# Splitting a per-group elementwise step into four parts placed apart, and a maximum into four pieces, in a six-stage image and token kernel

## Chip, cores and metric

One core of a Trainium2 chip. The metric is the device time of one execution of the whole program in microseconds (us); before the change it is 775.2 us, the median of 3 runs (773.73 to 776.05).

## What is computed

The input `x` is 32 images of 64 channels and 16x16 pixels, float32. Six residual stages follow each other:

```python
x = x + conv_gate_0(group_norm(x))        # max and mean over one axis, 5x5 taps, sigmoid gate
x = x + conv_gate_1(group_norm(x))        # three gated branches b1, b2, b3, mixed below
t = tokens(x)                             # (32, 256, 64)
t = t + windowed_attention(layer_norm(t)) # "l2": gates summed over a window of 16
t = t + experts_0(layer_norm(t))          # top 2 of 8 experts, 64 -> 256 -> 64, GELU
t = t + causal_attention(layer_norm(t))   # "l3": running softmax over the images
t = t + experts_1(layer_norm(t))
```

The second stage is where the change is. With `xn` the normalized input, each branch has a gate that depends on two of the three axes; the gate over rows needs, for every channel and row, the maximum and the mean over the 16 columns. The branches are mixed with softmax weights that depend on the channel:

```python
x_out  = (b1 + b2 + b3) / 3
wts    = softmax(conv1d(mean(x_out)))              # three weights per image and channel
result = x + wts[0] * b1 + wts[1] * b2 + wts[2] * b3
```

## The kernel before

The program is written engine by engine, with the order of every engine's instructions given by hand and semaphores between them. Nothing is planned by a tool: an engine works through its own list and stops where a semaphore is short.

**Convolution stages** (up to about 90 us). `X` holds all pixels on chip: 128 partitions are two images of 64 channels, and 16 such pairs (`BP`) lie behind each other, each of 256 pixels. VectorE (`dve`) does the sums of group norm (`group_norm`), the reductions and the gates, TensorE (`pe`) the sums over channels and the tap convolutions (`conv`, L741), ScalarE (`act`) the tanh of the gates and half of `xn`, POOL (GpSimd) the powers for reciprocal square roots. In the second stage VectorE takes the maximum over the 16 columns of all maps at once (L1087, `zmax`, name `hcmax` in the semaphore's numbering), right behind the variance `var1`; then come four small `bn` steps, the column input `zcw` (L1103), from which TensorE computes the first of the two gate convolutions, half of `xn` (L1105), and the row input `zhc` (L1114), which uses `zmax` and feeds the second gate convolution.

**The last maps.** The residual sum of the second stage is done for two pairs of images at a time, in eight groups (`last_maps(g)` on VectorE, L1177 to L1190). A group is five instructions: the sum of the two gates (L1181), times `xn` (L1183), added to `X` (L1185), and two that add the third branch, one for each pair (L1188). Each waits for the one ahead. When a group is done, TensorE turns it from channels to tokens (four transposes, L825), and ScalarE copies the result to `T` (L587), from which the token stages read.

**Token stages.** The work is cut into slots, named A and B and numbered by `k`: (A, -2), (B, -2), (A, -1), (B, -1), (A, 0), (B, 0), and so on to (A, 16). Each slot does the eight experts of one layer for one pair of images (`main`), the attention of another pair (`att`, "l2" or "l3"), the routing of a third (`prep`), and the ends of earlier ones (`fin`, `tail`). The first four have no experts yet: they are the fill, where one engine waits for the next and TensorE runs matmuls without use between the others (`idle_matmuls`). `slots(t)` of every engine gives its order in a slot:

- VectorE: `norm_apply`, the ends of the last attention, `multiply(0)`, `low_half` for the attention and the routing, **the group of last maps**, `project_sum`, `multiply(1)`, `route_first` (L1336 to L1325), `score`, `route_second`, `norm_tokens`, `multiply(2)`, `end`, `gates`, `norm_stats`, `norm_variance`, `gates_end`, `gated` or `exponentials`, `multiply(3)`. A `multiply` (L1228) scales the output of one pair of experts: it waits for TensorE's second matmuls (`mm2`, L882) of that pair. In the fill (`early`) the norm steps come ahead of `multiply(0)`.
- TensorE: `mm1` (L836, L837) and `mm2` (L882) of the experts; between them, in the first quarter `windows` and `route_turn`, in the second the transposes of tokens (`turn`, L927) and `project` (L938), in the third `route` (L963) and `end_sum` (L902, which reuses the bank that `route_first` reads and so waits for it). The `mm2` of a slot's third pair is its last work in the slot; that of the fourth pair is done in the next.
- ScalarE: the GELUs (L602) and the small functions between them.

Two tables say where the groups are. On VectorE group g is done within slot `MAPS_AT[g]`. On TensorE and ScalarE the transposes and the copy of group g stand at the head of slot `TURN_AT[g]`, ahead of everything else in it:

```python
MAPS_AT = (("A", -2), ("B", -2), ("B", -1), ("A", 0), ("B", 0), ("A", 1), ("B", 1), ("A", 2))
TURN_AT = (("A", -2), ("A", -1), ("A", 0), ("B", 0), ("A", 1), ("B", 1), ("A", 2), ("B", 2))
```

Group 0 is done before the slots begin. TensorE's wait ahead of the transposes, the same before and after the change, is for the group's last instruction on VectorE:

```python
pe.wait_ge(conv_v, CONV_V[f"x2_{2 * g + 1}"])
```

Of the kernel before, what the change touches and what calls it, by code (L numbers as in the profile page):

```python
# [29 lines left out]
ALU = mybir.AluOpType  # L30
ACT = mybir.ActivationFunctionType
AX = mybir.AxisListType

P = 128
B, C, H, W = 32, 64, 16, 16
HW = H * W
BP = B // 2
# [13 lines left out]
XG = 4  # L51
# [44 lines left out]
def build(nc, x, consts, sel_img, sel_pair, scal, taps, hw_rows, ws, w2a, w2b, b1, b2, out):  # L96
    with ExitStack() as ctx:
# [31 lines left out]
        X = sb("X", [P, BP, HW])  # L129
        xn = sb("xn", [P, BP, HW])  # L130
# [6 lines left out]
        zmax = sb("zmax", [P, BP, W])  # L137
# [122 lines left out]
        def part(ap, g):  # L260
            return ap[:, g * XG:(g + 1) * XG, :].rearrange("p b (h w) -> p b h w", w=W)
# [5 lines left out]
        def rows_of(ap, lo, hi):  # L267
            return bc(ap[:, lo:hi, :].unsqueeze(2), [P, hi - lo, H, W])

        def cols_of(ap, lo, hi):  # L270
            return bc(ap[:, lo:hi, :].unsqueeze(3), [P, hi - lo, H, W])

        def maps_of(ap, lo=None, hi=None):
            return (ap if lo is None else ap[:, lo:hi, :]).rearrange("p b (h w) -> p b h w", w=W)
# [7 lines left out]
        def number(table, *names):  # L282
            for n in names:
                table[n] = len(table) + 1
# [6 lines left out]
               "zs0", "zm0", "zss0", "zms0", "rh", "g0r", "g0m", "g01")  # L291
        for g in range(NG):
            number(CONV_V, f"xa_{g}", f"x1_{g}", *[f"st1_{b}" for b in range(g * XG, g * XG + XG)])
        number(CONV_V, "cwg0", "cwg1", "mean1", "dev1", "sq1", "m21", "cw1", "var1", "hcmax", "bns", "bnm", "bnb", "bnh",
               "zcm", "shift", "zcw", *[f"xn_{b}" for b in range(BP // 2)], "zhm0", "zhm", "zhc",
               *[f"zhw_{g}" for g in range(NG)], "gcw", "pw0", "ps0",
               *[f"zhw_{g}" for g in range(NG, 2 * NG)],
               "ghc", "pw1", "ps1", "pa", "ghw", "ghh", "ghl", *[f"gx_{b}" for b in range(BP)],
# [710 lines left out]
        def _(dve):  # L1009
            own = Steps(dve, conv_v)  # L1010

            def v(name):

                dve.wait_ge(conv_v, CONV_V[name])
# [69 lines left out]
                own.did(dve.tensor_tensor(tmpw[:], tmpw[:], bc(g0m[:].unsqueeze(1), [P, 2, BP, W]), ALU.subtract))  # L1084

            group_norm("1", gate_means)
            own.did(dve.tensor_reduce(zmax[:], X[:].rearrange("p b (h w) -> p b h w", w=W), AX.X, ALU.max))  # L1087

            dve.wait_ge(conv_p, CONV_P["bnr"])
            own.did(dve.tensor_tensor(bn[:, :, 0], bn[:, :, 1], bn[:, :, 3], ALU.mult))  # L1090
# [6 lines left out]

            mb2, rb2 = (bc(a[:].unsqueeze(1).unsqueeze(3), [P, 2, BP, W]) for a in (mean, rstd))
            own.did(dve.tensor_tensor(tmpw[:], tmpw[:], mb2, ALU.subtract))
            dve.wait_ge(conv_p, CONV_P["rstd1"])  # L1100
            own.did(dve.scalar_tensor_tensor(shift[:], mean[:], -1.0, rstd[:], ALU.mult, ALU.mult))
            v("zcm")
# [2 lines left out]
                own.did(dve.tensor_scalar(xn[:, bp, :], X[:, bp, :], mean[:, bp:bp + 1], rstd[:, bp:bp + 1],  # L1105
                                          ALU.subtract, ALU.mult))

            v("hcmax")
            v("zcw")
            own.did(dve.tensor_tensor(tmpw[:, 0], zmax[:], mb, ALU.subtract))  # L1110
            dve.wait_ge(conv_t, CONV_T["wsum1"])
            own.did(dve.tensor_tensor(tmpw[:, 1], ps[:, 7, 0:BP * H].rearrange("p (b h) -> p b h", b=BP), mb, ALU.subtract))
# [61 lines left out]
            own.did(dve.tensor_tensor(ghc[:], ghc[:], bc(logit[:, 1, :].unsqueeze(2), [P, BP, H]), ALU.mult))  # L1174
            v("ahc")

            def last_maps(g):  # L1177

                lo, hi = 2 * g, 2 * g + 2
                both = maps_of(branches[g])  # L1180
                own.did(dve.tensor_tensor(both, rows_of(gcw, lo, hi), cols_of(ghc, lo, hi), ALU.add))  # L1181
                v(f"v_{g}")
                own.did(dve.tensor_tensor(both, both, maps_of(xn, lo, hi), ALU.mult))  # L1183
                v(f"vx_{g}")
                own.did(dve.tensor_tensor(maps_of(X, lo, hi), maps_of(X, lo, hi), both, ALU.add))  # L1185
                v(f"vs_{g}")
                for bp in range(lo, hi):
                    own.did(dve.scalar_tensor_tensor(X[:, bp, :], gxn[:, bp, :], logit[:, 2, bp:bp + 1], X[:, bp, :],  # L1188
                                                     ALU.mult, ALU.add))
                assert own.n <= len(CONV_V)  # L1190
# [5 lines left out]
            def slots(t):  # L1196
# [16 lines left out]
                def multiply(p):  # L1213

                    if p == 0:
                        if t.fin is None:
                            return
                        slot_no, ff, q = t.n - 1, t.fin[0], NP - 1
                    else:
                        if main is None:  # L1220
                            return
                        slot_no, ff, q = main, t.main[0], p - 1
                    dve.wait_ge(mm2_done, slot_no * NP + (q + 1))
                    dve.wait_ge(wb_ready, slot_no * NP + (q + 1))
                    if q >= 2 or not first:

                        dve.wait_ge(added, slot_no * (NP - 1) + (q - 1 if q < NP - 1 else 1))
                    dve.scalar_tensor_tensor(prod[:, q % 2, :], yps, b2s[:, ff, q:q + 1], wb[:, q % 2, :],  # L1228
                                             ALU.add, ALU.mult).then_inc(scaled, 1)

                def norm_tokens():

                    if t.next_att is not None:
                        which, b = t.next_att
                        if which == "l3":
                            dve.wait_ge(fin_v[0], b * 2 + 2)
                        elif isinstance(b, int) and b in TURNED:
                            dve.wait_ge(conv_s, CONV_S[f"T_{TURNED[b]}"])
                    if t.next_prep is not None:
                        which = ("l2", "l3")[t.next_prep[0]]  # L1240
                        dve.wait_ge(tailed[which], (t.next_prep[1] + 1) * TAIL_V[which])
# [9 lines left out]
                def norm_variance():  # L1251

                    if t.next_att is None and t.next_prep is None:
                        return
                    lo, hi = chain_range(t.next_att, t.next_prep)
                    q, m = nst[next_slot][:, lo:hi], nsm[next_slot][:, lo:hi]
                    nm.wait()
                    nm.did(dve.tensor_tensor(m[:, :, 0:2], q[:, :, 1:3], q[:, :, 4:6], ALU.add))
                    nm.did(dve.tensor_tensor(m[:, :, 2], q[:, :, 1], q[:, :, 4], ALU.subtract))
                    nm.wait()  # L1260
                    nm.did(dve.tensor_tensor(m[:, :, 3], m[:, :, 2], m[:, :, 2], ALU.mult))
                    nm.wait()
                    nm.did(dve.scalar_tensor_tensor(m[:, :, 4], m[:, :, 3], float(D // 4), m[:, :, 1], ALU.mult, ALU.add))
                    nm.wait()
                    skipped = 2 * NT - (hi - lo)
                    absent = NT if t.next_att is None else 0
                    dve.tensor_scalar(m[:, :, 5], m[:, :, 4], 1.0 / D, LN_EPS, ALU.mult, ALU.add).then_inc(nm.sem, 1 + skipped)
                    nm.n += 1 + skipped
                    assert nm.n == NORM_PRE
                    dve.tensor_scalar(m[:, :, 6], m[:, :, 0], -0.5, None, ALU.mult).then_inc(nm.sem, 1 + absent)  # L1270
# [56 lines left out]
                def route_first():  # L1327
                    if t.prep is None:
                        return
                    dve.wait_ge(ct[chain], i_prep * 3 + 2)  # L1330
                    if not (isinstance(i_prep, int) and i_prep == 0):
                        dve.wait_ge(cp[chain], i_prep * PREP_P)
                    at = S_BG + t.prep[0] * NE
                    bias = bc(sc[:, at:at + NE].unsqueeze(1), [P, NT, NE])
                    parts = mps["f"][:, 0:2 * NT * NE].rearrange("p (q r e) -> p q r e", r=2, e=NE)
                    pr.did(dve.tensor_tensor(rt[f2][:, L], parts[:, :, 0, :], bias, ALU.add))  # L1336
                    pr.wait()
                    pr.did(dve.tensor_tensor(rt[f2][:, L], parts[:, :, 1, :], rt[f2][:, L], ALU.add))
                    assert pr.n == PREP_L
                    largest(L, M1, EQ, KEY, R1, ONE)  # L1340
# [160 lines left out]
                if early:  # L1501
                    norm_tokens()
                    norm_stats()
                    norm_variance()
                multiply(0)
                if layer is not None:
                    low_half(la, layer, att, "l")
# [2 lines left out]
                causal_out()  # L1510
                if t.prep is not None:
                    low_half(pr, chain, i_prep, "f")
                if isinstance(t.k, int) and (t.slot, t.k) in MAPS_AT[1:]:
                    last_maps(MAPS_AT.index((t.slot, t.k)))
                project_sum()
                multiply(1)
                route_first()
                score()
                maxima()
# [2 lines left out]
                ends_first = t.next_att is not None and t.next_att[0] == "l3"  # L1522
                if not ends_first and not early:
                    norm_tokens()
                multiply(2)
                end()
                if ends_first:
# [2 lines left out]
                if not early:  # L1530
                    norm_stats()
                    norm_variance()
                gates_end()
                gated()
                exponentials()
                multiply(3)

            last_maps(0)
            pipeline(dve, slots)


# [90 lines left out]
```

## Time and profile before

| What | Value |
|---|---|
| runs | 775.2 us (median of 3) |
| profiled execution | 775.2 us, span 772.7 us |
| TensorE (PE) busy | 707.3 us, 92% of the span |
| VectorE (DVE) busy | 585.2 us, 76% |
| ScalarE (ACT) busy | 528.0 us, 68% |
| POOL busy | 266.3 us, 34% |
| granted TensorE clock, mean | 0.967 |
| chain that ended last | PE 52%, DVE 22%, ACT 11%, issue 10% |

The page also cuts the span into 40 equal slices of 19.3 us; a digit is the busy share in tenths, and PEclk the granted TensorE clock in tenths of full speed:

```profile
PE   4489667899899999999999999999999999999996
DVE  6695678788878878787878787878787878888432
ACT  0051013877777787878788878787878788888873
PEclk9899776999999999999999999999999999999999
```

A busy TensorE is not one at its peak, since matmuls are pipelined and their ends modelled. "Idle before" with an arrow names the engine and line whose end released the waiting instruction.

### The profile page before, as it was taken

To read this page: it belongs to the slowest core of one execution; us is meant where nothing else is said; L and a number is where in the kernel's file an instruction comes from. 1 tells how busy PE (TensorE), PEld (TensorE's weight loads), DVE (VectorE), ACT (ScalarE), POOL (GpSimd) and SP (SyncE) were. 2 spreads that over 40 slices of the span, in tenths; PEclk is the share of its full clock that TensorE was granted. 3 is DMA by queue.
4 is the path that set the end of the run, shared out by engine and by line. 5 is a ranking of instruction groups with operands and counts; after the bars stand their busy time and mean duration, and the time that the engine had idled before them with its cause. 6 is when DMAs were issued, how large, how long until landed. Compare 5 with 4: busy or idle time off the path is not lost.

```text
span 772.7 us, 13688 instructions
## 1 busy us (share of the span) xinstructions
PE 707.3 (92%) x3287; PEld 421.7 (55%) x3287; DVE 585.2 (76%) x2214; ACT 528.0 (68%) x1107; POOL 266.3 (34%) x416
## 2 busy tenths in 40 slices
PE   4489667899899999999999999999999999999996
PEld 4378445455454555555555555555555555555553
DVE  6695678788878878787878787878787878888432
ACT  0051013877777787878788878787878788888873
POOL 4115022132333434343434343434343433333421
PEclk9899776999999999999999999999999999999999
DMA  7900000000000000000000000000000000000000
GB/s 197 227 18 1 1 0 0 1 0 2 1 1 0 1 8 0 9 1 7 0 7 0 7 0 7 0 7 0 7 0 7 0 8 0 8 1 7 8 8 14
DMA packets 10248, 11.06 MB, mean 14 GB/s; under 512 B 6304, under 2 KB 8992, under 8 KB 10016
## 3 DMA queue, kind: packets, MB, share of 16 engines
q1 hardware_dynamic: 9840, 9.63, 5.3%
q10 hardware_dynamic: 368, 0.97, 0.5%
q8 instruction: 16, 0.26, 0.1%
q14 instruction: 24, 0.20, 0.1%
HBM read 8.50 MB, written 2.10 MB: 14 GB/s over the span
## 4 chain that ended last, share of the span: by engine, by line
PE 52%; DVE 22%; ACT 11%; issue 10%; POOL 3%; DMA 1%; ACTq 0%; DVEq 0%; POOLq 0%
PE ps L882 20%; PE ps L836 10%; PE ps L837 8%; ACT bands L640 4%; ACT wsf L602 3%; DVE ts_l L1291 2%; PE ps L741 2%; PE ps L873 2%; PE ps L938 2%; PE ps L902 2%; ACT ts_l L632 1%; ACT rT L674 1%; DVE nst_B L1249 1%; PE ps L963 1%; POOL nrs_B L470 1%
## 5 line engine op out<-in xcount | busy, mean ns | idle before, releaser
L602 ACT ACTIVATE wsf<-ps,b1s 128x512 f32<-128x512 f32 x512 | 331.1, 689 | 96.1 <-PE ps L837 94.1
L882 PE MATMUL ps<-wsf,w 128*64 128x512 f32 x1024 | 248.8, 606 | 1.3 <-DVE bands L1228 1.0
L1228 DVE SCALAR_TENSOR_TENSOR bands<-ps,b2s,bands 128x512 f32<-128x512 f32 x128 | 95.8, 749 | 52.3 <-PE ps L882 50.1
L462 POOL TENSOR_TENSOR gxn<-gxn,bands 128x512 f32<-128x512 f32 x64 | 82.1, 1282 | 122.7 <-DVE T L1493 65.8
L882 PEld LDWEIGHTS ps<-wsf,w 128*64 128x64 f32 x1024 | 62.9, 136 | 99.4 <-issue 83.2
L836 PE MATMUL ps<-ts_pa,wsx 128*128 128x512 f32 x256 | 108.2, 423 | 0.4 <-ACT wsf L602 0.4
L836 PE MATMUL ps<-ts_pb,wsx 128*128 128x512 f32 x256 | 107.5, 420 | 0.0
L837 PE MATMUL ps<-ts_pa,wsx 128*128 128x512 f32 x256 | 101.7, 397 | 0.0
L837 PE MATMUL ps<-ts_pb,wsx 128*128 128x512 f32 x256 | 101.2, 395 | 0.0
L488 POOL TENSOR_TENSOR bands<-bands 128x32 f32<-128x32 f32 x32 | 8.2, 257 | 230.2 <-DVE rs L1355 230.2
L836 PEld LDWEIGHTS ps<-ts_pa,wsx 128*128 128x128 f32 x256 | 48.7, 190 | 55.7 <-ACT wsf L602 32.3
L610 ACT ACTIVATE bands<-ps 128x512 f32<-128x512 f32 x128 | 76.4, 597 | 0.8
L836 PEld LDWEIGHTS ps<-ts_pb,wsx 128*128 128x128 f32 x256 | 48.4, 189 | 46.9 <-issue 25.9
L1291 DVE TENSOR_TENSOR ts_l<-ps,ts_l 64x256 fp32r<-64x256 f32 x64 | 27.0, 422 | 39.3 <-ACT ts_l L632 38.2
L873 PE MATMUL ps<-rT,selpr 128*128 128x512 f32 x128 | 55.8, 436 | 0.0
L837 PEld LDWEIGHTS ps<-ts_pa,wsx 128*128 128x128 f32 x256 | 48.7, 190 | 8.7
L837 PEld LDWEIGHTS ps<-ts_pb,wsx 128*128 128x128 f32 x256 | 48.5, 189 | 8.7
L462 POOL TENSOR_TENSOR gxn<-bands 128x512 f32<-128x512 f32 x32 | 41.2, 1288 | 19.6 <-DVE bands L1228 19.6
L632 ACT ACTIVATE ts_l<-ps 64x256 fp32r<-64x256 f32 x64 | 24.0, 374 | 12.5 <-PE ps L927 11.8
L470 POOL TENSOR_TENSOR nrs_B<-nsm_B,mhalf 128x4 f32<-128x4 f32 x16 | 16.3, 1017 | 45.6 <-DVE nsm_B L1270 45.6
L927 PE MATMUL ps<-cst,bands 128*128 128x128 f32 x128 | 23.5, 286 | 7.6 <-ACT bands L640 2.4
L938 PEld LDWEIGHTS ps<-wsx,ts_l 128*128 128x128 f32 x128 | 17.5, 198 | 21.3 <-DVE ts_l L1291 21.3
(229 smaller groups left out, 1128.2 us busy)
## 6 DMA issues: line engine op xcount, KB each, us to landing
wsf<-ws SPq DMA_DIRECT2D x2, 1092.0 KB, 13.7
X<-x SPq DMA_DIRECT2D x4, 512.0 KB, 7.7
out<-gxn SPq DMA_DIRECT2D x16, 128.0 KB, 1.7
bands<-taps SPq DMA_DIRECT2D x2, 496.0 KB, 9.4
mix<-sel_img ACTq DMA_DIRECT2D x1, 512.0 KB, 4.9
w<-w2a SPq DMA_DIRECT2D x1, 512.0 KB, 16.0
w<-w2b SPq DMA_DIRECT2D x1, 512.0 KB, 15.7
mhw<-hw_rows SPq DMA_DIRECT2D x16, 32.0 KB, 13.0
```

The costliest lines, as they stand in the source:

```text
L462: pool.tensor_tensor(yT[:], prod[:, 0, :] if p == 1 else yT[:], prod[:, p % 2, :], ALU.add).then_inc(added, 1)
L602: act.activation(hid[:, e // 2 % 2, e % 2, c, :], hps[e % 2][:, c, :], ACT.Gelu, bias=b1s[:, t.main[0], 2 * e + c:2 * e + c + 1]).then_inc ...
L610: act.activation(wb[:, p % 2, :], wps, ACT.Copy).then_inc(wb_ready, 1)
L632: act.activation(pair_of(ts[c][rows, :], r), pair_of(mps[bank][rows, 0:BT // 2]), ACT.Copy).then_inc(ca[c], 1)
L640: m = act.activation(tn[chain][:, q, :], T[:, bass.ds(b * BLK + q * D, D)], ACT.Identity, bias=nmb[t.slot][:, q:q + 1], scale=nrs[t.slot][ ...
L836: pe.matmul(dst, weights[0], tokens[0], start=True, stop=False)
L837: return pe.matmul(dst, weights[1], tokens[1], start=False, stop=True)
L873: pe.matmul(wps, selpr[:, p * P:(p + 1) * P], rT[f][:], start=True, stop=True).then_inc(spread_done, 1)
L882: m = pe.matmul(yps[h * D:(h + 1) * D, :], w2[layer][:, 2 * p + h, c, :], hid[:, p % 2, h, c, :], start=(c == 0), stop=(c == NC2 - 1))
L938: m = pe.matmul(mps["l"][:, q * 2 * n:(q + 1) * 2 * n].rearrange("p (r a) -> p r a", r=2), ts[layer][:, q * P:(q + 1) * P], wsx[:, :, at:a ...
L1228: dve.scalar_tensor_tensor(prod[:, q % 2, :], yps, b2s[:, ff, q:q + 1], wb[:, q % 2, :], ALU.add, ALU.mult).then_inc(scaled, 1)
L1291: s.did(dve.tensor_tensor(pair_of(ts[c][others, :], i), pair_of(mps[bank][rows, 0:BT // 2]), pair_of(ts[c][rows, :], i), ALU.subtract))
```

## The change

The maximum over columns is taken in four pieces of four pairs each, `row_max(0)` to `row_max(3)`: the first two after the subtraction that prepares `zcw`, the other two after `xn`. `last_maps` gets an argument for one of its parts: 0 (sum of gates), 1 (times `xn`), 2 (added to `X`), 3 (the two instructions with the third branch). Group 1 has its parts 0 and 1 ahead of the slots, right after group 0, and parts 2 and 3 in slot (A, -2) after `norm_variance`. Group 2 has parts 0 and 1 in (A, -1) and parts 2 and 3 in (B, -1), where the group stood. Groups 3 to 7 stay in their slots of `MAPS_AT`, with part 0 after `multiply(1)`, part 1 after `norm_tokens`, part 2 after `norm_variance` and part 3 after `multiply(3)`. The numbering of VectorE's semaphore follows the new order. TensorE's, ScalarE's and POOL's programs are not touched.

```diff
-            own.did(dve.tensor_reduce(zmax[:], X[:].rearrange("p b (h w) -> p b h w", w=W), AX.X, ALU.max))
+
+            def row_max(g):
+                own.did(dve.tensor_reduce(zmax[:, g * XG:(g + 1) * XG, :], part(X, g), AX.X, ALU.max))
...
             own.did(dve.tensor_tensor(tmpw[:], tmpw[:], mb2, ALU.subtract))
+            row_max(0)
+            row_max(1)
             dve.wait_ge(conv_p, CONV_P["rstd1"])
...
-            v("hcmax")
-            v("zcw")
+            row_max(2)
+            row_max(3)
+            v("hcmax_3")
...
-            def last_maps(g):
-
+            def last_maps(g, part=None):
+
+                if g is None:
+                    return
                 lo, hi = 2 * g, 2 * g + 2
                 both = maps_of(branches[g])
-                own.did(dve.tensor_tensor(both, rows_of(gcw, lo, hi), cols_of(ghc, lo, hi), ALU.add))
-                v(f"v_{g}")
-                own.did(dve.tensor_tensor(both, both, maps_of(xn, lo, hi), ALU.mult))
-                v(f"vx_{g}")
-                own.did(dve.tensor_tensor(maps_of(X, lo, hi), maps_of(X, lo, hi), both, ALU.add))
+                if part in (None, 0):
+                    own.did(dve.tensor_tensor(both, rows_of(gcw, lo, hi), cols_of(ghc, lo, hi), ALU.add))
+                if part in (None, 1):
+                    v(f"v_{g}")
+                    own.did(dve.tensor_tensor(both, both, maps_of(xn, lo, hi), ALU.mult))
+                if part in (None, 2):
+                    v(f"vx_{g}")
+                    own.did(dve.tensor_tensor(maps_of(X, lo, hi), maps_of(X, lo, hi), both, ALU.add))
+                if part not in (None, 3):
+                    return
                 v(f"vs_{g}")
...
                     norm_variance()
+                    if isinstance(t.k, int) and (t.slot, t.k) == ("A", -2):
+                        last_maps(1, 2)
+                        last_maps(1, 3)
                 multiply(0)
...
-                if isinstance(t.k, int) and (t.slot, t.k) in MAPS_AT[1:]:
-                    last_maps(MAPS_AT.index((t.slot, t.k)))
+                group = MAPS_AT.index((t.slot, t.k)) if isinstance(t.k, int) and (t.slot, t.k) in MAPS_AT[1:] else None
+                if isinstance(t.k, int) and (t.slot, t.k) == ("A", -1):
+                    last_maps(2, 0)
+                    last_maps(2, 1)
+                elif group == 2:
+                    last_maps(2, 2)
+                    last_maps(2, 3)
+                if group is not None and group < 3:
+                    group = None
                 project_sum()
                 multiply(1)
+                last_maps(group, 0)
                 route_first()
...
                     norm_tokens()
+                last_maps(group, 1)
                 multiply(2)
...
                     norm_variance()
+                last_maps(group, 2)
                 gates_end()
                 gated()
                 exponentials()
                 multiply(3)
+                last_maps(group, 3)
 
             last_maps(0)
+            last_maps(1, 0)
+            last_maps(1, 1)
             pipeline(dve, slots)
```

## Rows read from the trace of the kernel before

**Rows 1.** TensorE's waits, 139 to 255 us: total us, times, longest us.

```profile
PE ps L902 <- DVE bands L1338: 6.1, 4, 2.7
PE ps L882 <- DVE bands L1228: 0.6, 1, 0.6
```

**Rows 2.** Timeline, convolution stages: start us, us, engine, line, operation, [idle before].

```profile
18.70 1.87 DVE L1018 TENSOR_REDUCE zmax<-X 128x64 f32<-128x1024 f32 x1
...
47.87 4.41 DVE L1087 TENSOR_REDUCE zmax<-X 128x256 f32<-128x4096 f32 x1
48.04 2.90 POOL L445 TENSOR_TENSOR rstd<-st,mhalf 128x16 f32<-128x16 f32 x1 [25.34 <-DVE st L1046]
...
53.58 0.69 DVE L1103 TENSOR_TENSOR zcw<-tmpw,rstd 128x512 f32<-128x512 f32 x1
...
54.42 6.47 PE L741 MATMUL ps<-zcw,bands 128*128 128x256 f32 x28 [1.29 <-DVE zcw L1103]
```

**Rows 3.** Timeline of VectorE in the fill.

```profile
95.13 0.61 DVE L1249 BATCH_NORM_STATS2 nst_B<-T 128x6 f32<-128x64 f32 x4 [1.44 <-ACT T L587]
...
97.82 0.98 DVE L1282 TENSOR_SCALAR bands<-T,nsm_B,nrs_B 128x64 f32<-128x64 f32 x4 [1.05 <-POOL nrs_B L470]
...
104.38 0.29 DVE L1367 TENSOR_TENSOR bands<-ps,sc 128x128 f32<-128x128 f32 x1
...
114.64 0.29 DVE L1367 TENSOR_TENSOR bands<-ps,sc 128x128 f32<-128x128 f32 x1 [1.15 <-PE ps L938]
```

**Rows 4.** Timeline of TensorE in the fill.

```profile
105.15 1.08 PE L825 MATMUL ps<-cst,X 128*128 128x128 f32 x4 [0.47 <-DVE bands L1369]
...
108.33 0.46 PE L951 MATMUL ps<-bands,cst 128*128 128x130 f32 x2 [0.88 <-DVE bands L1413]
...
129.16 1.08 PE L825 MATMUL ps<-cst,X 128*128 128x128 f32 x4 [1.96 <-DVE bands L1369]
```

**Rows 5.** Timeline of VectorE, slot (B, 0): the group, `multiply(2)`, `multiply(3)`.

```profile
162.31 0.69 DVE L1181 TENSOR_TENSOR mix<-gcw,ghc 128x512 f32<-128x512 f32 x1
...
164.49 0.88 DVE L1188 SCALAR_TENSOR_TENSOR X<-gxn,logit,X 128x256 f32<-128x256 f32 x2
...
169.86 0.74 DVE L1228 SCALAR_TENSOR_TENSOR bands<-ps,b2s,bands 128x512 f32<-128x512 f32 x1
...
175.61 0.74 DVE L1228 SCALAR_TENSOR_TENSOR bands<-ps,b2s,bands 128x512 f32<-128x512 f32 x1
```

**Rows 6.** Timeline of TensorE, slot (B, 0) and the head of (A, 1).

```profile
164.41 0.51 PE L963 MATMUL ps<-wsx,ts_pa 128*128 128x16 f32 x4
...
167.15 0.63 PE L902 MATMUL ps<-cst,gxn 128*128 128x128 f32 x4 [0.97 <-DVE bands L1338]
167.71 1.94 PE L882 MATMUL ps<-wsf,w 128*64 128x512 f32 x8
...
173.73 0.66 PE L825 MATMUL ps<-cst,X 128*128 128x128 f32 x4
```

**Rows 7.** Timeline, end of slot (A, 1): TensorE's next group, VectorE's `multiply(3)`.

```profile
195.15 0.66 PE L825 MATMUL ps<-cst,X 128*128 128x128 f32 x4
...
196.96 0.74 DVE L1228 SCALAR_TENSOR_TENSOR bands<-ps,b2s,bands 128x512 f32<-128x512 f32 x1
```

**Rows 8.** Windows: stretch, us, busy PE, PEld, DVE, ACT, POOL, PEclk, DMA, GB/s.

```profile
208.40:211.00 2.60, 0.00 (x0) 0.00 (x0) 2.45 (x8) 1.02 (x3) 0.00 (x0) 1.00 0.00 0
212.00:216.00 4.00, 4.00 (x12) 1.70 (x9) 3.12 (x14) 0.56 (x2) 1.14 (x3) 0.57 0.00 0
```

**Rows 9.** Timeline, VectorE beside POOL's addition and power, slot (A, 0).

```profile
150.50 1.28 POOL L462 TENSOR_TENSOR gxn<-bands 128x512 f32<-128x512 f32 x1 [0.20 <-DVE bands L1228]
150.82 0.99 DVE L1394 TENSOR_TENSOR wg<-wg 128x4 f32<-128x4 f32 x1
153.83 1.02 POOL L470 TENSOR_TENSOR nrs_B<-nsm_B,mhalf 128x4 f32<-128x4 f32 x1 [0.97 <-DVE nsm_B L1270]
153.92 0.16 DVE L1403 TENSOR_TENSOR wg<-wg 128x4 f32<-128x4 f32 x1
```

More of the change, by code:

```diff
@@ L293, in build @@
             number(CONV_V, f"xa_{g}", f"x1_{g}", *[f"st1_{b}" for b in range(g * XG, g * XG + XG)])
-        number(CONV_V, "cwg0", "cwg1", "mean1", "dev1", "sq1", "m21", "cw1", "var1", "hcmax", "bns", "bnm", "bnb", "bnh",
-               "zcm", "shift", "zcw", *[f"xn_{b}" for b in range(BP // 2)], "zhm0", "zhm", "zhc",
+        number(CONV_V, "cwg0", "cwg1", "mean1", "dev1", "sq1", "m21", "cw1", "var1", "bns", "bnm", "bnb", "bnh",
+               "zcm", "hcmax_0", "hcmax_1", "shift", "zcw", *[f"xn_{b}" for b in range(BP // 2)],
+               "hcmax_2", "hcmax_3", "zhm0", "zhm", "zhc",
                *[f"zhw_{g}" for g in range(NG)], "gcw", "pw0", "ps0",
```

## The prediction

> **What bounds the kernel now.** I read the page first: TensorE is busy 92% of the span, VectorE 76%. In its 40 slices TensorE shows nine tenths or more from the ninth on (154 us), but for one of eight (193 to 212 us), so whatever shifts before 250 us shifts the end one for one, and only the 250 us ahead of it can be won or lost. Next I read TensorE's waits in the five slots that carry groups 3 to 7 of the last maps (139 to 255 us): it lost 6.1 us in four waits at L902 for `route_first` on VectorE and 0.6 us in one wait for a multiplication, 6.7 us together [rows 1]. In these slots VectorE does the whole group (3.1 us) between `low_half` and `project_sum`, and `route_first` stands behind it. Last I read the timelines of VectorE and TensorE through the second convolution, the fill (90 to 139 us) and the five slots. The profiled execution took 775.2 us, which is also the median of the three runs; its span is 772.7 us, so 2.5 us lie around the span and I add changes of the span to 775.2.
>
> **Part 1, the maximum in four pieces.** The one reduction takes 4.41 us and everything of `zcw` stands behind it [rows 2]. A quarter at the same rate is 1.1 us; a piece of 1024 elements with strided reading took 1.87 us in the first convolution [rows 2], the upper end. I take 1.1, the same reading order. The `bn` steps and the subtraction now follow `var1` directly, two pieces (2.2 us) come after them and two after `xn`, so `shift` and `zcw` start 2.2 us earlier; POOL's `rstd`, which `shift` needs, is done at 48.04 + 2.90 = 50.94 [rows 2], about when the second piece ends (51.4), so it costs nothing. But TensorE waited only 1.29 us for `zcw` [rows 2]; before that it summed columns. Gain 1.3 us; with pieces at 1.87 us, 2 x 0.77 of the 2.2 us are lost and 0.7 remain. The later pieces put `zhc` back to about where it was, and its convolution comes after the first one, so that is hidden.
>
> **Part 2, the fill.** *First slots.* Parts 0 and 1 of group 1 (two instructions, 1.45 us) fill the 1.44 us in which VectorE waited for ScalarE's copy [rows 3]: free. Parts 2 and 3 (1.6 us) stand where it waited 1.05 us for POOL's power [rows 3]: 0.6 us late. In return the 3.1 us of group 1 leave the next slot. `project_sum` (104.38 [rows 3]) then waits for TensorE's projection, which is itself 0.7 us later than before, and starts about 1.3 us earlier. Behind the projection TensorE has five filler matmuls and the transposes of group 1; it stood free 0.47 us ahead of the transposes and 0.88 us ahead of the window matmuls [rows 4], so with the projection 0.7 us late it reaches the windows 0.7 us earlier, not 1.3. *Second slots.* Parts 0 and 1 of group 2 (1.45 us) replace a wait of 1.15 us for the projection [rows 3]: 0.3 us late, net 0.35 early. *Third.* 1.6 us remain in place of 3.1: another 1.5 us, and TensorE waited 1.96 us for just that at L825 [rows 4]. Sum of the fill: 1.8 us gained. Both ends: 0.5 us lost (if the first slots' gain falls to filler matmuls at the low clock) and 3 us gained.
>
> **Part 3, groups 3 to 7.** Part 0 (0.7 us) is all that still stands ahead of `route_first`; part 1 comes before the second multiplication, part 2 after `norm_variance`, part 3 (two instructions, 0.88 us [rows 5]) behind the last multiplication of the slot. So the 6.7 us at L902 and at the multiplication go. The longest of those waits, 2.6 us without a matmul, was followed by 4 us at a mean granted clock of 0.57, half rate (1.2 of 2.4 GHz) for most of them [rows 8]; at full rate that is 4 x 0.43 = 1.7 us, which goes too. Gain 8.4 us.
>
> What becomes late is the transpose of the group on TensorE (L825). TensorE's program is unchanged: it does these transposes at the head of the next slot and waits there for the last instruction of part 3, and every later matmul is queued behind that wait. ScalarE's copy of the group (L587) heads its own slot and waits for the transposes, so the GELUs stand still as well. In slot (B, 0), for example, L825 began at 173.73 without a wait [rows 6], 8 us after the group was ready (164.49 + 0.88 [rows 5]). VectorE's last multiplication of that slot began only at 175.61 [rows 5]: it runs after TensorE has left the slot, and part 3 is now behind it.
>
> The working for that slot: from the group's start at 162.31 to the end of the last multiplication at 175.61 + 0.74 = 176.35 VectorE had no idle stretch [rows 5], and in the new order it does the same instructions, with part 3 last. It gains one wait: `project_sum` (2 x 0.3), a multiplication (0.7) and part 0 (0.7) from 162.3 on end at 164.3, and the routing matmuls that `route_first` reads end at 164.41 + 0.51 = 164.92 [rows 6], so 0.65 us idle. Part 3 ends near 177.0. TensorE, without its 0.97 us at L902 [rows 6], is at L825 at 172.8. It waits 4.2 us. Slot (A, 1), the other kind (causal attention): last multiplication ends 196.96 + 0.74 = 197.7, with 0.5 us idle 198.2; TensorE at 195.15 [rows 7] less its share of the 6.1 us, 193.7; 4.5 us. Five groups have this pattern, and I take 4.3 us each: 21.5 us. Below, the wait cannot be under 1.7 us (a multiplication, 0.74, and part 3, 0.88, behind TensorE's last matmul, with hand-overs); above, 5.6 us, if each slot meets one POOL addition (1.28 us [rows 9]).
>
> Each wait is longer than the one that was followed by the half clock, so I charge 1.7 us [rows 8] to each: 8.5 us. The trace has only this one instance, so the bounds are 0 and half as much again, 2.5 us each.
>
> The pieces on VectorE can also meet POOL. An addition of 128x512 on POOL (1.28 us from 150.50) held up a tiny `wg` product on VectorE that began at 150.82 and ended, 0.99 us later, with it; but during POOL's power (1.02 us from 153.83) a like product took 0.16 us [rows 9]. Part 2 stands right where that power runs, so by these rows it costs its plain 0.69 us. The Trainium skill, "SBUF — State Buffer", section "Who interferes with whom", says that a VectorE instruction with two SBUF inputs contends with a GpSimd instruction that reads SBUF, and that the later one is blocked until the first has ended. The trace agrees for the addition and not for the power; by the rule part 2 would wait 1.0 us more in each of five slots, and the sum would be 5 us higher.
>
> **Sum.** -1.3 - 1.8 - 6.7 - 1.7 + 21.5 + 8.5 = +18.5 us: 775.2 + 18.5 = 793.7 us.
>
> **Rivals.**
> - *The wait without the clock* (TensorE resumes at full rate): 775.2 - 11.5 + 21.5 = 785.2. For it: three of the four waits at L902 are shorter, and the half clock is seen behind the longest only. Against: that one was 2.6 us, and these are longer [rows 8].
> - *The parts are held up by POOL* (part 2 blocked during the power, or a part behind an addition): about 1 us more in each slot, 798.7. For it: the 0.99 us product; against: the 0.16 us one [rows 9]. The Trainium skill's rule gives the same.
> - *The other side: the wait at its smallest.* While TensorE stands, VectorE goes ahead; if it so reaches the last multiplication before TensorE's last matmul of the slot, the wait is 1.7 us and the clock may hold: 5 x 1.7 = 8.5 against 11.5 gained, -3.0, 772.2 us. The turning point is 11.5 / 5 = 2.3 us a wait. Against: the last multiplication stands 5.8 us behind the second (169.86 to 175.61 [rows 5]), the new order puts part 2 in between, and the second waits for a matmul group (167.71 + 1.94 = 169.65) that ends only 4.1 us before TensorE reaches L825 [rows 6]. Both move together, so no head start of VectorE helps.
> - *No wait at L825 at all*, only the gains: 763.7. It would need part 3 ahead of the last matmuls, and the code has it behind.
>
> **Numbers.** Forecast 0.69, without the clock 0.10, held up by POOL 0.12, smallest wait 0.06, no wait 0.03. Low end: waits of 3.6 us (18.0), 0.5 us each for the clock (2.5) and 3 us from the fill, with -1.3 and -8.4 as above, give +7.8, 783; that leaves out the last two rivals. High end: waits of 5 us (25.0), 2.5 us each for the clock (12.5) and 0.5 us lost in the fill give +28.3, 803. Under 0.3% (2.3 us) a measurement can't tell a difference from none; the smallest wait gains just over that, so it is counted half as faster and half as no change. Faster 0.06 (half of 0.06, and the 0.03), within 0.03, slower 0.91.
>
> **What would show it.** Right: TensorE's waits list L825 for VectorE's part 3 five times, some 4 us each, and no longer L902 for `route_first`; the granted clock falls after each; the first matmul of the second convolution comes 1.3 us earlier and the main slots start about 3 us earlier; from the sixth slot on the slots have their old length. Wrong: L825 without waits, waits under 2.3 us, a clock that stays at 1.00, or the multiplication at the end of a slot ahead of TensorE's last matmuls.

## The result and the profile after

The changed kernel takes 797.4 us (median of 6 runs, 793.4 to 799.3) against 775.5 us before: ratio 1.0255, 95% interval 1.0230 to 1.0281, 2.6% slower. The forecast was 793.7 us, range 783 to 803. The profiled execution took 796.75 us with a span of 793.9 us, 21.2 us more than before. The longer of the six runs are those with the lower mean granted clock (spans of 795.3 to 796.5 us at 0.938 to 0.943, 791.0 to 793.9 at 0.953 to 0.955), but the kernel before varies in the same way (771.0 us at 0.970, 777.5 at 0.951), so this alone says nothing of the loss.

The page of the changed kernel in its 40 slices (busy tenths; PEclk is the granted clock):

```profile
PE   5498567798778999999999999999999999999996
DVE  6696877775677678787878787878787878887532
PEclk9789787898989899999999999999999999999999
```

The slices from the eighth to the thirteenth (139 to 258 us) show TensorE at 7 to 9 tenths and a clock that goes up and down; before the change the clock stood at nine there. The fourteenth (to 278 us) still has the clock at eight, since the last of the waits below ends at 259.96; from 278 us on both rows show nines, as before. TensorE's waits in the whole execution, total us, times, longest us:

```profile
PE ps L826 <- DVE X L1201: 22.2, 6, 4.6
...
PE ps L883 <- DVE bands L1241: 0.7, 3, 0.3
```

L826 is L825 of before, moved one line down; L1201 is part 3. Six waits for part 3 are counted: the first, 1.56 us at 93.93, is that of group 0, which was there before; the other five, 20.6 us together, are groups 3 to 7. The waits at `route_first` that [rows 1] showed are gone from the list.

The head of slot (B, 0) in the timeline (start us, us, engine, line, operation, idle before it and what ended it); it answers to [rows 5] and [rows 6], one slot earlier:

```profile
142.01 0.75 DVE L1241 SCALAR_TENSOR_TENSOR bands<-ps,b2s,bands 128x512 f32<-128x512 f32 x1 [0.57 <-PE ps L883]
...
148.77 1.94 PE L883 MATMUL ps<-wsf,w 128*64 128x512 f32 x8
...
151.39 0.68 DVE L1196 TENSOR_TENSOR X<-X,mix 128x512 f32<-128x512 f32 x1
151.49 1.46 POOL L471 TENSOR_TENSOR nrs_B<-nsm_B,mhalf 128x4 f32<-128x4 f32 x1 [0.97 <-DVE nsm_B L1283]
153.14 0.75 DVE L1241 SCALAR_TENSOR_TENSOR bands<-ps,b2s,bands 128x512 f32<-128x512 f32 x1
153.80 0.87 DVE L1201 SCALAR_TENSOR_TENSOR X<-gxn,logit,X 128x256 f32<-128x256 f32 x2
...
154.73 1.12 PE L826 MATMUL ps<-cst,X 128*128 128x128 f32 x4 [4.02 <-DVE X L1201]
...
181.19 1.12 PE L826 MATMUL ps<-cst,X 128*128 128x128 f32 x4 [4.13 <-DVE X L1201]
208.12 1.12 PE L826 MATMUL ps<-cst,X 128*128 128x128 f32 x4 [3.93 <-DVE X L1201]
233.65 1.11 PE L826 MATMUL ps<-cst,X 128*128 128x128 f32 x4 [4.59 <-DVE X L1201]
259.96 1.11 PE L826 MATMUL ps<-cst,X 128*128 128x128 f32 x4 [3.93 <-DVE X L1201]
```

TensorE's last matmuls of slot (A, 0) end at 148.77 + 1.94 = 150.71. VectorE's last multiplication comes 2.4 us later, part 3 behind it ends at 154.67, and the transposes start 0.06 us after that. The next head of a slot is 26.5 us on; the same distance was 21.1 us before (152.66 to 173.73).

The windows view over that wait (stretch, us, busy PE, PEld, DVE, ACT, POOL, PEclk, DMA, GB/s), to be read beside [rows 8]:

```profile
146.00:150.00 4.00, 4.00 (x19) 2.10 (x17) 3.83 (x16) 2.74 (x6) 2.62 (x6) 1.00 0.00 0
150.00:154.00 4.00, 0.71 (x4) 0.00 (x0) 3.73 (x18) 0.26 (x1) 2.95 (x4) 0.88 0.00 0
154.00:158.00 4.00, 3.27 (x10) 2.79 (x11) 1.57 (x6) 1.69 (x3) 0.29 (x2) 0.50 0.00 2
158.00:162.00 4.00, 4.00 (x19) 2.58 (x19) 1.03 (x3) 2.64 (x6) 0.27 (x1) 0.77 0.00 0
162.00:166.00 4.00, 3.93 (x23) 2.58 (x20) 1.76 (x4) 3.92 (x11) 2.28 (x2) 1.00 0.00 0
```

The clock falls to 0.50 near the end of the wait and stays there until about 160: TensorE has waited 4 us and then works some 5 us at half rate. Behind the other four waits it worked 6.0, 3.0, 4.7 and 5.7 us at half rate.

In the convolution stages:

```profile
22.88 6.28 PE L742 MATMUL ps<-z,bands 128*128 128x256 f32 x20 [2.69 <-DVE rstdh L1064]
...
49.49 0.19 DVE L1047 TENSOR_SCALAR st<-ps 128x16 f32<-128x16 f32 x1 [1.02 <-PE ps L736]
...
50.92 2.34 DVE L1090 TENSOR_REDUCE zmax<-X 128x64 f32<-128x1024 f32 x2
53.25 0.69 DVE L1108 TENSOR_TENSOR zcw<-tmpw,rstd 128x512 f32<-128x512 f32 x1
54.67 6.41 PE L742 MATMUL ps<-zcw,bands 128*128 128x256 f32 x28
```

The first convolution, whose code is untouched, took 6.28 us at a partly halved clock in this execution and 4.64 us in the one of before, so that `var1` (L1047) came 1.71 us later (47.78 before). Group 0 began only 0.19 us later than before (90.82 against 90.63): the four pieces gave 1.5 us, and the convolution of `zcw` now starts without a wait. The slots start (`low_half` of slot (A, 0), 138.53 against 139.84) 1.31 us earlier: another 1.5 us from the fill. This last figure is not firm: experiment 2, whose program up to there is that of before, starts its slots at 138.80, 1.0 us earlier than the profile of before.

Where the 21.2 us of the span come from: first convolution +1.7 (chance), pieces -1.5, fill -1.5, the waits at `route_first` and the multiplication -6.7, the half clock behind the longest of them -1.7, waits for part 3 +20.6. That makes +10.9; the other 10.3 us are left over, and I put them down to the half clock behind the five waits, 2.1 us each. Experiment 4 measures this term by itself.

### The profile page after: what moved, and what is told of

The parts are those of the page before. It is cut to its first block, busy times and chain, and to the rows that moved or that the text cites. A ratio compares the mean times of both kernels' runs of the same rounds, so it can differ in the third digit from the quotient of the medians.

```text
span 793.9 us, 13690 instructions
## 1 busy us (share of the span) xinstructions
PE 716.4 (90%) x3287; PEld 432.2 (54%) x3287; DVE 586.0 (74%) x2217; ACT 529.0 (67%) x1107; POOL 272.9 (34%) x416
## 4 chain that ended last, share of the span: by engine, by line
PE 51%; DVE 23%; ACT 11%; issue 10%; POOL 3%; DMA 1%; ACTq 0%; DVEq 0%; POOLq 0%
PE ps L883 17%; PE ps L837 10%; PE ps L838 8%; ACT bands L641 4%; ACT wsf L603 3%; DVE ts_l L1304 3%; PE ps L939 2%; PE ps L742 2%; PE ps L874 2%; DVE nst_B L1262 2%; ACT rT L675 1%; PE ps L964 1%; ACT ts_l L633 1%; PE ps L903 1%; POOL nrs_B L471 1%
## 5 line engine op out<-in xcount | busy, mean ns | idle before, releaser
L837 PE MATMUL ps<-ts_pb,wsx 128*128 128x512 f32 x256 | 109.4, 427 | 0.0
L838 PE MATMUL ps<-ts_pb,wsx 128*128 128x512 f32 x256 | 103.2, 403 | 0.0
L838 PE MATMUL ps<-ts_pa,wsx 128*128 128x512 f32 x256 | 102.5, 400 | 0.0
L489 POOL TENSOR_TENSOR bands<-bands 128x32 f32<-128x32 f32 x32 | 10.1, 317 | 219.3 <-DVE rs L1368 219.3
L837 PEld LDWEIGHTS ps<-ts_pb,wsx 128*128 128x128 f32 x256 | 49.7, 194 | 46.4 <-issue 23.5
L838 PEld LDWEIGHTS ps<-ts_pb,wsx 128*128 128x128 f32 x256 | 49.6, 194 | 9.0
L471 POOL TENSOR_TENSOR nrs_B<-nsm_B,mhalf 128x4 f32<-128x4 f32 x16 | 18.1, 1130 | 43.0 <-DVE nsm_B L1283 43.0
L939 PEld LDWEIGHTS ps<-wsx,ts_l 128*128 128x128 f32 x128 | 17.5, 198 | 21.5 <-DVE ts_l L1304 21.5
```

What stands on the lines that cost most here:

```text
L837: pe.matmul(dst, weights[0], tokens[0], start=True, stop=False)
L838: return pe.matmul(dst, weights[1], tokens[1], start=False, stop=True)
L939: m = pe.matmul(mps["l"][:, q * 2 * n:(q + 1) * 2 * n].rearrange("p (r a) -> p r a", r=2), ts[layer][:, q * P:(q + 1) * P], wsx[:, :, at:a ...
```

## Experiments

The theory: part 3 ends after TensorE's last matmuls of the slot, TensorE's list has the transposes next, so it and everything behind it stand for 4 us, five times, and work at half rate afterwards. The rivals were: a cost of the three edits together, VectorE as the bound of the slots wherever TensorE waits, and the splitting rather than the place of part 3. Each run has its ratio to the kernel before, taken beside it on the same chip; the ratios are those on record, and differ by up to 0.3% from the quotient of the two medians.

**1. Maximum and fill alone.** Groups 3 to 7 whole where they stood.

```diff
-                if group is not None and group < 3:
-                    group = None
+                if group is not None and group >= 3:
+                    last_maps(group)
+                group = None
                 project_sum()
```

> The four pieces of the maximum and the split groups 1 and 2 as changed; groups 3 to 7 whole at their old place. If the parts of groups 3 to 7 carry the whole loss (my theory), this is faster than before by the two small terms, 1.3 to 1.5 us each: 772.5 us (771.5 to 774), TensorE's waits for route_first are back (about 6 us) and it waits nowhere for the transposes of groups 3 to 7. If the fill or the maximum cost something that the profile of the changed kernel hid, it is 776 us or more.

Measured: 772.3 us against 777.2, ratio 0.9948 (0.9928 to 0.9968). TensorE's waits between 130 and 285 us:

```profile
PE ps L903 <- DVE bands L1351: 6.0, 4, 2.7
...
PE ps L883 <- DVE bands L1241: 0.6, 1, 0.6
```

These are the two rows of [rows 1] again, and L826 is not in the list. The two small edits gain 0.3 to 0.7%, where 0.4% was expected (3 us); the loss is not in them.

**2. Groups 3 to 7 alone.** Maximum in one piece, groups 1 and 2 whole in their slots. The lines shown are against the changed kernel, without those of the maximum and of group 1 in slot (A, -2).

```diff
-                if isinstance(t.k, int) and (t.slot, t.k) == ("A", -1):
-                    last_maps(2, 0)
-                    last_maps(2, 1)
-                elif group == 2:
-                    last_maps(2, 2)
-                    last_maps(2, 3)
                 if group is not None and group < 3:
+                    last_maps(group)
                     group = None
...
-            last_maps(1, 0)
-            last_maps(1, 1)
```

> Only groups 3 to 7 in parts; maximum and groups 1 and 2 as before. Theory (five waits of TensorE at the head of a slot for part 3, and the half clock after each): 797.4 + 3 = about 800 us (797 to 803), five waits of 3.9 to 4.6 us. Rival (the loss belongs to the three edits together, for instance because the fill moves VectorE ahead): clearly under 795 us, with other waits.

Measured: 797.5 us against 777.2, ratio 1.0272 (1.0236 to 1.0308). In the profile of this kernel the line of the waits reads (L825 here is the transpose, L1195 part 3):

```profile
PE ps L825 <- DVE X L1195: 20.6, 5, 4.6
```

The same five waits, the same 20.6 us. Together with experiment 1 (-0.5% and +2.7%) this makes +2.2%, which agrees with the +2.6% of the whole change within the intervals; whether this kernel is slower than the changed one by the 3 us that were expected, the intervals don't tell.

**3. The transposes one slot later.** The changed kernel with one line different on TensorE and ScalarE.

```diff
-        TURN_AT = (("A", -2), ("A", -1), ("A", 0), ("B", 0), ("A", 1), ("B", 1), ("A", 2), ("B", 2))
+        TURN_AT = (("A", -2), ("A", -1), ("A", 0), ("A", 1), ("B", 1), ("A", 2), ("B", 2), ("A", 3))
```

> The changed kernel, but TensorE turns (and ScalarE copies) each of groups 3 to 7 one slot later, so that part 3 is done a whole slot ahead. Theory: the five waits and the clock losses behind them go (20.6 + 10.5 us), the gains stay (6.7 us of waits, 1.7 us of clock, 3 us ahead of the slots): 797.4 - 31 = 766 us (763 to 769), faster than both kernels. Rival (VectorE alone is the bound of these slots, whatever TensorE waits for): waits of some 3 us appear elsewhere, for windows or multiplications, and the time is 775 us or more.

Measured: 767.0 us (765.7 to 769.7) against 777.2, ratio 0.9874 (0.9845 to 0.9903): the fastest of all, 1.3% better than the kernel before. Its list of TensorE's waits from 130 to 285 us, whole:

```profile
PE ps L928 <- ACT bands L641: 1.9, 1, 1.9
PE ps L952 <- DVE bands L1426: 1.1, 3, 0.5
PE ps L883 <- DVE bands L1241: 0.7, 2, 0.3
PE ps L837 <- ACT wsf L603: 0.4, 1, 0.4
PE ps L939 <- DVE ts_l L1304: 0.2, 1, 0.2
```

Neither the wait for part 3 nor that for `route_first` is left. VectorE does exactly what it does in the changed kernel, so it isn't the bound: that rival falls. What was late was the place of the transposes in TensorE's list, seen from where part 3 was put.

**4. TensorE kept busy in the wait.** The changed kernel with fillers ahead of the five waits.

```diff
+                if g >= 3:
+                    pe.wait_ge(wb_ready, (t.n - 1) * NP + 3)
+                    idle_matmuls(16)
                 pe.wait_ge(conv_v, CONV_V[f"x2_{2 * g + 1}"])
```

> The changed kernel with 16 filler matmuls of 512 columns (16 x 0.215 = 3.4 us at full rate) on TensorE ahead of each of the five waits, so that it isn't idle while VectorE finishes. Theory: the waits for part 3 end when they did, but the granted clock holds at 1.00, and the 10.5 us that the half clock costs go: 787 us (784 to 790). Rival (the half clock costs little, since the engines wait for each other there anyway): 794 us or more. Second rival (the filler delays the transposes): over 797 us.

Measured: 786.4 us (783.6 to 786.5) against 777.2, ratio 1.0111 (1.0074 to 1.0148). The difference of the ratios to the changed kernel's is 0.0144, about 11 us of 776, and by the two intervals 3.5 us more or less. The timeline of this kernel at the head of slot (B, 0) (L846 are the fillers, L829 the transposes, L1204 part 3):

```profile
151.91 4.00 PE L846 MATMUL ps<-wsx,selpr 128*128 128x512 f32 x16
155.07 0.87 DVE L1204 SCALAR_TENSOR_TENSOR X<-gxn,logit,X 128x256 f32<-128x256 f32 x2
156.00 0.66 PE L829 MATMUL ps<-cst,X 128*128 128x128 f32 x4
```

The windows view of the same stretch, with the columns as above:

```profile
150.00:154.00 4.00, 4.00 (x18) 2.21 (x18) 3.76 (x20) 1.54 (x3) 2.87 (x6) 1.00 0.00 0
154.00:158.00 4.00, 3.91 (x20) 2.96 (x19) 2.80 (x9) 1.31 (x3) 1.57 (x3) 1.00 0.01 2
158.00:162.00 4.00, 4.00 (x23) 2.23 (x22) 1.49 (x4) 3.80 (x9) 1.28 (x1) 1.00 0.00 0
```

(The added wait is for ScalarE's last reading of the bank that the fillers write.) The fillers took 4.00 us, not the 3.4 that were expected, and ended with part 3. The transposes still start when part 3 ends (155.94), so the wait costs what it did, but the clock stays at 1.00 and the next slot is 24.1 us long (156.00 to 180.09) instead of 26.5. So the half clock is worth about 11 us of the loss, 2.2 us for each wait, and the waits themselves the rest. The profiles say the same slot by slot. After the transposes VectorE stands until TensorE's next results are there; behind the third of the five, first in the changed kernel and then here:

```profile
214.35 0.75 DVE L1241 SCALAR_TENSOR_TENSOR bands<-ps,b2s,bands 128x512 f32<-128x512 f32 x1 [4.51 <-PE ps L883]
...
209.12 0.75 DVE L1244 SCALAR_TENSOR_TENSOR bands<-ps,b2s,bands 128x512 f32<-128x512 f32 x1 [3.17 <-PE ps L886]
```

In the four slots this stand is 4.97, 5.38, 4.51 and 4.78 us in the changed kernel, and 2.61, 2.61, 3.17 and 2.61 with the fillers. The differences, 2.4, 2.8, 1.3 and 2.2 us, go with the 5.1, 6.0, 3.0 and 4.7 us that TensorE worked at half rate there: 0.46 us lost for each of them.

**5. Only part 3 at the end.** Parts 0 to 2 done together where the whole group stood.

```diff
                 if group is not None and group < 3:
                     group = None
+                for i in range(3):
+                    last_maps(group, i)
                 project_sum()
                 multiply(1)
-                last_maps(group, 0)
...
-                last_maps(group, 1)
...
-                last_maps(group, 2)
```

> The changed kernel, but of groups 3 to 7 only part 3 stands at the end of the slot; parts 0 to 2 are done together where the whole group stood before. My theory, that VectorE's work from the group to part 3 has hardly a wait in it and so sets when the transposes can start: the slots are as long as in the changed kernel less the 0.6 us that VectorE waits there, 794.5 us (792 to 798); waits for route_first come back (2 to 3 us in all) and the five waits for part 3 shrink by as much. Rival (the waits of TensorE add up): 797.4 + 2.5, 800 us or more. Second rival (it is the splitting into four places that costs, part 3 alone at the end is harmless): under 785 us.

Measured: 791.95 us (791.6 to 793.0) against 775.9, ratio 1.0191 (1.0144 to 1.0237), just below the 792 to 798 that were expected. Its waits of TensorE:

```profile
PE ps L826 <- DVE X L1201: 17.1, 5, 3.5
PE ps L903 <- DVE bands L1351: 2.4, 3, 1.8
```

The 2.4 us at L903 came back, and the waits for part 3 shrank by 3.5 us: the waits don't add up, they share the time until part 3. From the first of the five transposes to the last, 152.73 to 255.26, there are 102.5 us; in the changed kernel, 154.73 to 259.96, 105.2. That is 0.7 us less in each of the four slots. It can't be put down to the 0.57 us that VectorE waits for the multiplication in the changed kernel (142.01, above) and doesn't here, since the clock differed too: behind the third wait, of 3.4 us, it did not fall at all (the windows view behind it, then VectorE's next stand).

```profile
205.50:209.50 4.00, 4.00 (x20) 2.05 (x18) 0.72 (x5) 3.95 (x9) 1.29 (x1) 1.00 0.00 0
...
209.53 0.75 DVE L1241 SCALAR_TENSOR_TENSOR bands<-ps,b2s,bands 128x512 f32<-128x512 f32 x1 [3.17 <-PE ps L883]
```

VectorE's stand there is the 3.17 us of experiment 4, without a filler. In the four slots it is 16.9 us against 19.6 in the changed kernel, which would make up the 2.7 us alone. The part at the end alone brings most of the loss (1.9 of 2.6%); the splitting of the rest isn't its cause.

**6. Parts 1 to 3 ahead of the third-quarter multiplication.**

```diff
-                last_maps(group, 1)
+                for i in (1, 2, 3):
+                    last_maps(group, i)
                 multiply(2)
...
-                last_maps(group, 2)
...
-                last_maps(group, 3)
```

> The changed kernel, but parts 1, 2 and 3 of groups 3 to 7 stand together after norm_tokens, ahead of the third-quarter multiplication; part 0 as changed. Theory: part 3 is done 1 to 2 us before TensorE reaches the transposes, so those waits go; the multiplication behind the parts is 1.6 us later, and TensorE waits for it, some 0.4 us in each of the three slots with windowed attention and 1.6 us in each of the two with causal attention: 767 + 4.4 = 771 us (768 to 774). Rival (part 3 still comes after TensorE's last matmuls, as VectorE is behind): waits for part 3 of over 1 us each and 778 us or more.

Measured: 773.9 us (772.4 to 775.9) against 775.9, ratio 0.9964 (0.9940 to 0.9988); the upper edge of what was expected. Its waits of TensorE from 130 to 285 us name L826 nowhere; the multiplication took its place:

```profile
PE ps L883 <- DVE bands L1241: 6.3, 5, 1.8
```

Singly 1.05, 0.61, 1.79, 1.07 and 1.79 us: the two with causal attention are as forecast (1.6), the three others 0.9 instead of 0.4. So with the transposes where they are, the group's 3.1 us stood in front of something in each of the three places tried: in front of `route_first` TensorE waited 6.7 us, with parts 1 to 3 in front of the third-quarter multiplication 6.3, with part 3 behind the last one 20.6 and the clock on top.

## Why the prediction came out so

- **What bounds the kernel.** Right: the loss lies in the five slots and the half clock behind the fifth. From VectorE's multiplication at 252.04 us before, 273.47 after, to the end every one is 21.4 us later. Of the 2.7 us by which the span moved more than the 18.5 forecast, the clock behind the waits makes 1.8, and the first convolution, which no term foresaw, 1.7; the other terms together gave 0.8 back.
- **Part 1.** Right: 1.5 us against 1.3 (1.5 in experiment 1 too, where the first convolution took 4.64 us). The pieces took 1.17 us each (2.34 for two), not 1.1; POOL's `rstd` was ready, and TensorE no longer waits for `zcw`.
- **Part 2.** The sum was 1.8 us, the trace gives 1.5 with the reserve named above. The first slots fell short: `project_sum` did start 1.0 us earlier (103.37 against 104.38 [rows 3]), but the window matmuls behind it then ran in part at half rate (0.64 us for the first two, 0.46 before [rows 4]), and VectorE was only 0.1 us early behind them (109.19 against 109.27). In the second slots it lost the 0.3 us that were worked out. The third brought its 1.5 us, though not at L825 [rows 4] as I had it: the transposes of group 2 started only 0.55 us earlier (128.61), since TensorE was still at its fillers at half rate (five of them in 2.48 us from 126.33). That cost nothing, because TensorE then waited 1.59 us for VectorE at the window matmuls (132.93), and VectorE was 1.3 us early (`project_sum` of (B, -1) at 127.07, 128.39 before).
- **Part 3, the gain.** Right for the waits: none of the 6.7 us is left, and experiment 1 has 6.6 us of it back. The 1.7 us of clock do not belong to the wait as firmly as the sum has it: experiment 1 has the same wait, and the clock did not fall behind it (last section).
- **Part 3, the wait.** Right in mechanism and near in size: five waits of 3.9 to 4.6 us, 20.6 us against 21.5. That VectorE's own order sets the end of part 3 is seen in slot (A, 0), where it stood no longer than 0.11 us from 142.01 to the end of part 3 at 154.67; in experiment 5 TensorE's waits at L903 likewise left the slots no longer. The added idle time was 0.57 us where 0.65 was worked out, but in another place: at the second multiplication, with 0.11 us at `route_first`, where the whole of it was forecast. That the sizes agree is luck.
- **The clock.** Mis-sized: 1.7 us for each wait, 8.5 in all, against 10.3 us left over in the profile and 11 us in experiment 4. I took the loss from the one earlier instance, where the idle stretch was 2.6 us and about 4 us at a mean of 0.57 followed [rows 8]. Behind a wait of 4 us the clock was down for longer, from 153 to 160 us, and as long behind three of the other four.
- **POOL.** Right for the sum, for another reason. Part 2 took its plain 0.68 us. But it started 0.1 us ahead of POOL's power, and now the power took 1.46 us where it had taken 1.02 [rows 9]. In experiments 1, 5 and 6, where part 2 stands elsewhere, the power took 1.02 us again. The rule of the Trainium skill ("SBUF — State Buffer", "Who interferes with whom": of two instructions that need the shared read port the later one is blocked until the first has ended) agrees with this in that POOL, the later one, took longer; but it took 0.44 us longer where the two overlapped for 0.58 (151.49 to 152.07), and the 0.16 us product inside a power in [rows 9] doesn't fit the rule. POOL's 0.44 us stood beside VectorE's work and reached no one on the path.
- **The rivals.** The smallest wait (1.7 us) and no wait at all did not occur. The wait without the clock would have given 785.2 us; experiment 4 makes that kernel and takes 786.4. The 797.4 us lie nearer to the 798.7 of the parts held up by POOL than to the forecast, by chance: part 2 took 0.68 or 0.69 us in each of the five slots.

## What to carry to other kernels

When work is spread into an engine's idle stretches, look first at who waits for its last piece, and where that wait stands in the waiting engine's list: here the last part alone stalled an engine that does everything in order. Splitting a step and moving its consumer belong together; with the consumer one slot later the same edit is 1.3% faster instead of 2.6% slower. A wait of TensorE costs more than its length when the granted clock falls behind it: here 4 us of waiting cost 6 (797.4 us against the 767.0 of experiment 3, five waits).

## What was not expected of the hardware

- The half clock behind a wait of 4 us cost 2.1 to 2.2 us on the average of five, and 16 filler matmuls in the wait kept the clock at 1.00 at no cost to the path (experiment 4).
- The clock also differs from one execution to the next where the code doesn't: the first convolution took 4.64 and 6.28 us in the two profiles. Experiments 3, 4 and 6 had a clock of 0.50 for some 7 us of slot (A, 0) (from 137 us on, in experiment 6 from 139), where the changed kernel had 1.00. What decides it there stays open.
- The clock does not fall behind every such wait. The wait of 2.71 us at `route_first` in (B, 1) was followed by half clock before the change [rows 8]; in experiment 1 the same wait was not, and the distance between the transposes around it was 22.5 us instead of 24.1:

```profile
208.13 0.63 PE L903 MATMUL ps<-cst,gxn 128*128 128x128 f32 x4 [2.70 <-DVE bands L1351]
...
208.50:212.50 4.00, 4.00 (x19) 2.12 (x18) 3.69 (x16) 1.86 (x5) 1.32 (x3) 1.00 0.00 0
```

- A VectorE instruction of 0.68 us that starts 0.1 us ahead of POOL's 128x4 power lengthens that power by 0.44 us (1.02 to 1.46, in all five slots of groups 3 to 7), though the power's own operands are tiny.
